# The last preparation steps of a two-layer graph network kernel moved into its first node pass

### What does this kernel compute?

```python
h = relu(layernorm(x))                         # 50000 x 256
deg = 1.0 + segment_sum(ones(E), dst)          # degree of each node
dinv = rsqrt(deg)
scaled = (h @ W + b) * dinv[:, None]
msg = segment_sum(scaled[dst], src)
x = x + (msg + scaled) * dinv[:, None]

h = relu(layernorm(x))                         # second layer:
tpw = mlp(edge_attr_16)                        # weights of every edge, 12500 x 4 x 64
# messages from h[src] and tpw, summed over dst; products, batch statistics over all nodes
x = x + normalised(products(messages) + h @ Wsc)
```

### Which lines change?

Preparation on VectorE stops after the degree, the masks' inputs and `alone`; the rest is spread over steps 2 to 6 of the node pass, TensorE's rank products over steps 3 and 5, and ScalarE's store of `node_tab` goes into its step 7. The first four groups of `x` are loaded ahead of the MLP's stores. `pace` lets the small transfers start once 8 groups are done, and then lets 10 of them go in every 3 groups, where it had allowed 3 in each group and the first 12 at once.

```diff
             def pace(n):
-                if n % 3 == 0 and n // 3 > 3:
-                    pool.wait_ge(p1["x1"].sem, 2 * (n // 3 - 3))
+                if n % 10 in (0, 4, 7):
+                    pool.wait_ge(p1["x1"].sem, 2 * (8 + n * 3 // 10))
...
             m = msg_tab[0:EDGES, :].rearrange("(p t) d -> p (t d)", t=T)
+            for k in range(4):
+                sp.dma_start(big[:, k, :], x_groups[0][k]).then_inc(x_in[k].sem, 16)
...
             def p1_step(s):                                  # sync engine
-                if s.live():
+                if s.live() and s.k >= 4:
...
-            pe.wait_ge(pre["has_dst"].sem, 1)
-            for k in range(J):
-                last = mm(bank[6][0:G, k:k + 1], has_dst[:, k * G:(k + 1) * G], ones[:, 0:1], start=True, stop=True)
-            last.then_inc(pre["in_column"].sem, 1)
-            mm(bank[5][:, 0:G * J], later[:, 0, 0:P], has_dst[:], start=True, stop=False)
-            pe.wait_ge(pre["in_column_sb"].sem, 1)
-            for k in range(J):
-                last = mm(bank[5][:, 0:G * J], in_column[:, k:k + 1].to_broadcast([G, P]), columns_later[:, k, :],
-                          start=False, stop=(k == J - 1))
-            last.then_inc(pre["rank"].sem, 1)
+            def rank_products(k):
+                if k == 3:
+                    ...                                       # the first five products above
+                if k == 5:
+                    ...                                       # the last four
...
                         last.then_inc(p1["xw"].sem, 1)
+                rank_products(s.k)                            # end of TensorE's p1_step
...
             s_act(deg[:], deg[:], ACT.Sqrt).then_inc(pre["root"].sem, 1)
-            act.wait_ge(pre["dinv"].sem, 1)
-            act.dma_start(node_tab..., of_node...).then_inc(pre["dinv_out"].sem, 16)
...
                     root(p1, "1", 0, s.slot(0, 2), J, s)      # end of ScalarE's p1_step
+                if s.k == 7:
+                    act.wait_ge(pre["dinv"].sem, 1)
+                    act.dma_start(node_tab..., of_node...).then_inc(pre["dinv_out"].sem, 16)
...
+            v.tensor_scalar(deg[:], ends, 1.0, None, ALU.add).then_inc(pre["deg"].sem, 1)
             v.tensor_scalar(has_dst[:], ends, 0.0, None, ALU.is_gt).then_inc(pre["has_dst"].sem, 1)
-            v.tensor_scalar(deg[:], ends, 1.0, None, ALU.add).then_inc(pre["deg"].sem, 1)
...
-            (alone * no_dst; reciprocal of w_src, * no_dst; copy of in_column; reciprocal of deg;
-             the rank from bank 5; dinv2; a wait for it)
+            def prepare_rest(k):                              # called in VectorE's p1_step
+                if k == 2:
+                    dve.wait_ge(pre["root"].sem, 1)
+                    link(v.reciprocal(dinv, deg[:]))
+                    link(v.tensor_tensor(dinv2[:], dinv, dinv, ALU.mult))
+                    link(v.tensor_tensor(alone[:], alone[:], no_dst[:], ALU.mult))
+                if k == 4:
+                    dve.wait_ge(pre["in_column"].sem, 1)
+                    v.tensor_copy(in_column[:], bank[6][0:G, 0:J]).then_inc(pre["in_column_sb"].sem, 1)
+                if k == 5:
+                    link(v.reciprocal(w_src, w_src))
+                    link(v.tensor_tensor(w_src, w_src, no_dst[:], ALU.mult))
+                if k == 6:
+                    dve.wait_ge(pre["rank"].sem, 1)
+                    ...                                       # the rank, in four operations on 128 x 392
```

More of the change, by code:

```diff
@@ L751, in _ @@
             mm(bank[4][:, 0:2 * P], zeros[:, 0:P], zeros[:, 0:2 * P], start=True, stop=False)
-            pe.wait_ge(pre["has_dst"].sem, 1)
-            for k in range(J):
-                last = mm(bank[6][0:G, k:k + 1], has_dst[:, k * G:(k + 1) * G], ones[:, 0:1], start=True, stop=True)
-            last.then_inc(pre["in_column"].sem, 1)
-            mm(bank[5][:, 0:G * J], later[:, 0, 0:P], has_dst[:], start=True, stop=False)
-            pe.wait_ge(pre["in_column_sb"].sem, 1)
-            for k in range(J):
-                last = mm(bank[5][:, 0:G * J], in_column[:, k:k + 1].to_broadcast([G, P]), columns_later[:, k, :],
-                          start=False, stop=(k == J - 1))
-            last.then_inc(pre["rank"].sem, 1)
+            def rank_products(k):
+                if k == 3:
+                    pe.wait_ge(pre["has_dst"].sem, 1)
+                    for c in range(J):
+                        last = mm(bank[6][0:G, c:c + 1], has_dst[:, c * G:(c + 1) * G], ones[:, 0:1], start=True,
+                                  stop=True)
+                    last.then_inc(pre["in_column"].sem, 1)
+                    mm(bank[5][:, 0:G * J], later[:, 0, 0:P], has_dst[:], start=True, stop=False)
+                if k == 5:
+                    pe.wait_ge(pre["in_column_sb"].sem, 1)
+                    for c in range(J):
+                        last = mm(bank[5][:, 0:G * J], in_column[:, c:c + 1].to_broadcast([G, P]),
+                                  columns_later[:, c, :], start=False, stop=(c == J - 1))
+                    last.then_inc(pre["rank"].sem, 1)
             def add_product(gram, n, a, b):
@@ L1014, in _ @@
             s_act(deg[:], deg[:], ACT.Sqrt).then_inc(pre["root"].sem, 1)
-            act.wait_ge(pre["dinv"].sem, 1)
-            act.dma_start(node_tab.rearrange("(g p j) a -> p g (j a)", p=P, j=J),
-                          of_node[:].rearrange("p (g j) a -> p g (j a)", j=J)).then_inc(pre["dinv_out"].sem, 16)
             def root(sm, which, k, a, n, s, d=0):
@@ L1072, in p1_step @@
                     root(p1, "1", 0, s.slot(0, 2), J, s)
+                if s.k == 7:
+                    act.wait_ge(pre["dinv"].sem, 1)
+                    act.dma_start(node_tab.rearrange("(g p j) a -> p g (j a)", p=P, j=J),
+                                  of_node[:].rearrange("p (g j) a -> p g (j a)", j=J)).then_inc(pre["dinv_out"].sem, 16)
             run_groups(act, 4, p1_step)
@@ L1319, in _ @@
                                         op1=ALU.mult))
[L1320 to L1333, removed]
@@ L1334, in _ @@
-            dve.wait_ge(pre["dinv"].sem, 1)
+            def prepare_rest(k):
[12 more added lines that the diff above has]
+                    dve.wait_ge(pre["rank"].sem, 1)
+                    v.tensor_scalar(of_node[:, :, 2], bank[5][:, 0:G * J], float(T), None, ALU.mult)
+                    link(v.tensor_copy(rank_hi[:], bank[5][:, 0:G * J]))
+                    link(v.tensor_scalar(rank_hi[:], rank_hi[:], 7, None, ALU.logical_shift_right))
+                    v.scalar_tensor_tensor(out=of_node[:, :, 2], in0=rank_hi[:], scalar=float(1 - EDGES),
+                                           in1=of_node[:, :, 2], op0=ALU.mult, op1=ALU.add).then_inc(pre["dinv"].sem, 1)
@@ L1378, in p1_step @@
                 kept = s.live(3) and s.even(3)
+                prepare_rest(s.k)
                 if s.live():
```

### What does the profiler show before the change?

The page is one execution under the profiler, slowest core; times in us unless marked ns, Lnnn a source line. Parts: engine busy times, 40 slices in busy tenths (PEclk is TensorE's granted clock), DMA queues, the critical chain, the costliest instruction groups (busy, mean ns, idle before and its releaser), DMA issues.

```text
span 2257.4 us, 53996 instructions
## 1 busy us (share of the span) xinstructions
PE 1790.1 (79%) x14344; PEld 1438.9 (64%) x14344; DVE 1782.6 (79%) x7827; ACT 1531.3 (68%) x3485; POOL 1096.1 (49%) x1064
## 2 busy tenths in 40 slices
PE   5986999999999889999957877849997777777000
PEld 3654777777777667777756666637886777777000
DVE  5775888888888677888668888848987999998554
ACT  3754777777767567878756666649996999999000
POOL 2105444444444357787657777654440212121566
PEclk9987999999999899999979999979998999999555
DMA  4694566566566457777646666557785888887775
GB/s 142 241 181 139 206 232 214 208 227 215 210 209 210 165 149 161 157 161 157 126 84 115 122 117 122 106 135 234 245 227 180 288 288 287 288 289 257 244 253 166
DMA packets 206640, 437.75 MB, mean 194 GB/s; under 512 B 49624, under 2 KB 87900, under 8 KB 206570
## 3 DMA queue, kind: packets, MB, share of 16 engines
q1 hardware_dynamic: 137018, 361.19, 46.6%
q0 software_dynamic: 56448, 74.95, 18.3%
q10 hardware_dynamic: 13104, 0.81, 1.2%
HBM read 220.18 MB, written 219.18 MB: 195 GB/s over the span
## 4 chain that ended last, share of the span: by engine, by line
PE 34%; issue 20%; ACT 15%; POOL 9%; DVE 7%; DMA 6%; SPq 5%; another core or an unknown queue 3%; ACTq 1%; DVEq 0%; POOLq 0%
PE bank L808 16%; ACT hb L1078 6%; PE bank L788 6%; POOL big L504 4%; POOL x_tab L515 3%; PE bank L804 3%; PE bank L767 2%; ACT ht L1227 2%; DVE st L1340 2%; POOL msg_tab L515 1%; PE bank L723 1%; DMA big<-x_tab,idx 1%; PE bank L741 1%; PE bank L734 1%
## 5 line engine op out<-in xcount | busy, mean ns | idle before, releaser
L808 PE MATMUL bank<-w_sb,ht 128*128 128x256 f32 x1568 | 401.7, 398 | 9.3 <-issue 9.1
L1340 DVE BATCH_NORM_STATS2 st<-big 128x6 f32<-128x256 f32 x882 | 315.3, 415 | 94.6 <-DMA big<-x_tab,idx 74.0
L808 PEld LDWEIGHTS bank<-w_sb,ht 128*128 128x128 f32 x1568 | 286.9, 193 | 89.7 <-issue 58.0
L788 PE MATMUL bank<-ident,hb 128*128 128x128 f32 x1568 | 212.7, 279 | 92.3 <-ACT hb L1078 75.1
L470 POOL DMA_INDIRECT node_edge<-node_tab,idx x196 | 188.8, 963 | 183.3 <-DVE x1b L1420 90.6
L504 POOL DMA_INDIRECT big<-x_tab,idx x196 | 194.0, 990 | 148.5 <-ACT h L1078 67.6
L788 PEld LDWEIGHTS bank<-ident,hb 128*128 128x128 f32 x1568 | 179.2, 143 | 123.0 <-issue 89.1
L560 POOL TENSOR_TENSOR big<-big,bias 128x256 f32<-128x256 f32 x98 | 72.0, 735 | 322.1 <-ACT hb L1078 284.0
L1039 ACT ACTIVATE hb<-big,rs 128x256 f32<-128x256 f32 x392 | 208.4, 594 | 20.6 <-DVE rs L1363 19.4
L1078 ACT ACTIVATE hb<-big,rs 128x256 f32<-128x256 f32 x392 | 214.1, 594 | 1.5 <-DVE rs L1363 1.4
L1050 ACT COPY ht<-bank 128x512 f32<-128x512 f32 x196 | 105.7, 589 | 148.5 <-PE bank L788 126.7
(11 more groups left out here) (247 smaller groups left out, 4414.3 us busy)
## 6 DMA issues: line engine op xcount, KB each, us to landing
big<-in_x_dram SPq DMA_DIRECT2D x97, 512.0 KB
x_tab<-x1b SPq DMA_DIRECT2D x97, 512.0 KB
big<-x_tab SPq DMA_DIRECT2D x97, 512.0 KB
out_dram<-x1b SPq DMA_DIRECT2D x97, 512.0 KB, 2.9
x_odd<-x1b SPq DMA_DIRECT2D x48, 512.0 KB
big<-x_odd SPq DMA_DIRECT2D x48, 512.0 KB
msg_tab<-zeros SPq DMA_DIRECT2D x50, 256.0 KB, 2.2
tpw_tab<-tpb SPq DMA_DIRECT2D x49, 256.0 KB, 2.0
```

The lines of the kernel that those rows point to most:

```text
L788: last = nc.tensor.transpose(bank[q][:, (2 * j + k) * P:(2 * j + k + 1) * P], hb[:, s.slot(2, 2), 2 * q + j, k * P:(k + 1) * P], ident[:])
L808: last = mm(y, ht[:, q, (2 * j + k) * P:(2 * j + k + 1) * P], w_sb[:, k, :], start=False, stop=(j == 1 and k == 1))
L1340: last = v.bn_stats(st[:, k, j, :], row)
```

### How fast was the old version?

| | before |
|---|---|
| time, median of 3 | 2256.05 us (2254.08 to 2265.23) |
| profiled execution, its own time | 2259.3 us |
| its span | 2257.4 us |
| TensorE busy | 1790.1 us (79%) |
| VectorE busy | 1782.6 us (79%) |
| ScalarE busy | 1531.3 us (68%) |
| GpSimd busy | 1096.1 us (49%) |
| TensorE mean granted clock | 0.921 |
| node pass, first to last store of its results issued | 166.1 to 792.9 us |

### Faster or slower?

The kernel now needs 2.0% more time.

The changed kernel takes 2297.71 us (median of 10 runs, 2292.71 to 2313.55), against 2254.16 us for the kernel before in the same comparison (10 runs). The ratio is 1.020, with a 95% interval of 1.017 to 1.022: it is slower, where a gain of 16 us was forecast. The profiled execution has a span of 2297.3 us.

The account below looks back on a forecast made before the run. TensorE was taken to bound the node pass at about 6.07 us a group, with the edge passes also waiting for the list. The pass gained about 20 us, the kernel 16: 2256 less 16, 2240 us, range 2224 to 2257.

Parts of the forecast that it names:

- The first transpose near 145.5 us, 11 us earlier, less 5 us for the early loads: Start of node pass: TensorE's first transpose moves from 156.8 to near 145.5 us; early loads ahead of stores cost 5 us.
- Moved work gives back 9 us: Node pass groups: rank products and some 9 us of VectorE work, moved into a pass with little slack, cost about 9 us.
- 23 us from the wait that vanishes: Early node pass: VectorE's 22.4 us wait for a store, reported only after 21 gathers, goes; 23 us saved.
- At most about seven gathers in a row when node_tab lands, 4 us, and nothing after: Node pass at node_tab's landing: the new pace has at most about seven gathers in a row, a smaller stall of 4 us.
- The list runs from 394 to 779 us, then gates: List of 98 scatters: starts near 394, ends near 779 us, after the node pass; first edge work near 784, before 800.6.
- The named way to a slower kernel: List chain slows to 4.2 us a pair, ends at 806, time 2262 us; no separate chance, slower overall 0.08.
- The node pass ends about 20 us sooner, the kernel is 16 us faster: End of node pass: last store, before at 792.9 us, about 20 us sooner; whole kernel 2256 less 16, 2240 us.

### Why was the prediction wrong?

The change spreads the last preparation over the first node pass (98 groups of 512 nodes), loads x early, and spaces 294 small transfers of GpSimd (196 gathers of node rows, 98 scatters that make a list) by a new rule, the pace: none before eight groups are done, then 4, 3 and 3 in three groups. It was forecast to take 2240 us and took 2297.7, 2.0% more than the kernel before.

**The main cause is the new spacing.** Put alone into the kernel before, it cost 37 us (2287.5 against 2250.1 us), where the whole change cost 43.6 (2297.7 against 2254.2). The rest of the change, of which the gain was expected, cost a little more: against the kernel with only the new spacing, the changed one issued the pass's last store at 814.8 instead of 810.4 us. The spacing acts on the path in two ways:

- *It makes runs.* Three gathers in a row cost the node pass nothing (two groups take 12.2 us with them and without). Four cost 1.4 us (a group of 8.6 instead of 7.2 us; about 3 us in the kernel before with only the new spacing), six 5.5 us on average, seven about 6 us (a group of 12.3 to 13.1 instead of 7.2, and the next one up to 1 us longer), and the 21 of the kernel before cost 22.4. The bunching is what counts: with the old rate of three a group, let go six at a time, the kernel took 2318 us instead of 2250. The new rule joins four and three into seven once in six groups, since groups end alternately 5.0 and 7.2 us apart. From group 9 to group 36 the pass lost 38 us. A part of this is TensorE's clock, which fell once the engine had stood idle: right behind a run of seven the granted clock had a mean of 0.80 over 8.5 us, and eight products took 3.37 us that took 1.99 later.
- *It begins late.* The first gather is at 222.8 us instead of 173.8, and the 98 gathers ahead of the list, slowed by their own runs' effect on the groups that release them, take 216 us instead of 191. So the list begins at 439.3 instead of 365.0. Its 98 scatters need 378 to 394 us from first to last in all eight kernels traced here. It ended at 826.1, behind the node pass, and the edge passes wait for both: VectorE waited 14.8 us for the last small transfer.

With three a group from the same late start, the node pass ended at 765.1 instead of 814.8 us, but the kernel gained only about 20 us (2275.9 us), as the edge passes then waited 38.1 us for the list. With three a group as soon as three groups are done, in the kernel before, there were no runs over three and the list began only 15 us later than before; the time was 2238 us against 2251.9. So 14 us were to be had without moving any preparation. Even there VectorE waited 17.5 us for the list; whether an earlier list gives more, no run shows.

The steps of the prediction in turn:

- *The first transpose near 145.5 us, 11 us earlier, less 5 us for the early loads.* Right in sum, 151.6 against 156.8, but by two misses that cancel. The loads cost the MLP stage 6 us (its end went from 140.9 to 147.2; with the loads put back it was 141.2), but they also bring x in time for the first group. With them put back the first transpose came at 150.9. Their net cost is 0.7 us at the first transpose and 1.5 us at the first store. I had counted the price and not what it bought, and even without that price the first transpose was far from 145.5 us.
- *Moved work gives back 9 us.* It gave back 4.5: against the kernel with only the new pace, the changed one led by 4.5 us at group 0 and by nothing at group 3. That counts only the early steps; the part in group 7 comes below.
- *23 us from the wait that vanishes.* Right in size: 22.3 us ahead at group 3, 23.5 at group 6, and with only the spacing changed 22.3 at group 3 too. The reason given, a store whose landing is reported late, is not shown: the releaser of that wait is not in the profile, and TensorE, too, ran only 13 instructions between 184 and 200 us.
- *At most about seven gathers in a row when node_tab lands, 4 us, and nothing after.* This is the step that failed. There were ten at the landing of the node table, and after them four runs of seven in the steady part, which the sum did not contain at all. Together with shorter runs they took 38 us. The rate was checked and the bunching was not, although the alternation of 5.0 and 7.2 us and the 1.26 us of a gather stood in the trace of the kernel before.
- *The store of node_tab inside the pass.* It was not priced. It took 27.4 us to land instead of 20.9, and group 7 took 12.6 us, of which VectorE waited 6.5 us for the landing of another store of the pass, issued 3 us behind this one. In all four traced kernels that make this store inside the pass, group 7 took 11.4 to 13.3 us and VectorE waited 5.3 to 7.2 us in it for that store; with only the pace changed it took 6.4, and the changed kernel stood 8.4 us behind that one at group 8. That the one store slowed the other is the likely reading; no run moves it alone.
- *The list runs from 394 to 779 us, then gates.* The mechanism and the length were right (387 us measured, 385 predicted). Its start was 45 us late, since the gathers began late and the pass that releases them was held: the 98 gathers ahead of it took 216 us, where ten in three groups of 6.07 us would make about 178. The named way to a slower kernel, a slower chain of scatters, was not what happened: a scatter and its gather took 4.0 us, as before.
- *The node pass ends about 20 us sooner, the kernel is 16 us faster.* The terms named for the pass (11 and 23 less 4, 9 and 5) make 16, not 20; and 98 pairs of 4.0 us from 394 us on end at 786, not 779. Neither slip is large beside the miss.

The store's landing and group 7, by the line of the store and the chain of waits of the changed kernel (the store of the odd group's rows, issued behind it, took 14 us to land), then VectorE's wait for that landing in the timeline:

```profile
L1080 ACTq DMA_DIRECT2D node_tab<-of_node x1: 410/410/410, 194.5 to 194.5; - x1
...
DMA to landing us min/median/max: 27.4/27.4/27.4
```

```profile
197.41 13.96 DMA x_odd<-x1b
```

```profile
211.50 0.16 DVE L1421 SCALAR_TENSOR_TENSOR rs<-mv,rs 128x4 f32<-128x4 f32 x1 [6.45 <-DMA x_odd<-x1b]
```

What stays open is what a run takes from the other engines. In a run of seven TensorE starts one product each 1.42 us from the fifth gather on, while gathers are issued each 1.26 us, and its idle time has no releaser in the profile. In the run of 21 of the kernel before the transfers moved only 1 GB/s between 184 and 200 us and their engines were busy 6% of the time, so it was not a large amount of data that held TensorE up there. Busy time by stretch of the kernel before (stretch, us, busy time and instructions of PE, PEld, DVE, ACT, POOL, then PEclk, DMA share, GB/s):

```profile
184.00:200.00 16.00, 4.69 (x13) 2.45 (x13) 0.00 (x0) 0.00 (x0) 12.24 (x13) 0.55 0.06 1
```

One guess is that the gathers hold up the delivery of instructions; no run isolates it. The Trainium skill ("DMA: Bandwidth & Descriptors", section "Queues, rings and completion order") says that each DMA engine goes round between the queues at packet granularity. The large transfers agree with that during a run of seven, at 254 GB/s; TensorE was busy only 1.55 us of the same 4.5 us.

### What carries over to other kernels?

A pace has two numbers, the rate and the longest run. Write out the release times against the actual, uneven times of the steps that release them, and look for places where one batch is still going when the next is allowed. Small transfers that form a serial chain have a length of their own (here 378 to 394 us): work back from the moment their result is needed to the latest start, before making them wait. And a transfer moved ahead or behind is priced in both stages, the one that it leaves and the one that it enters.

### What did the runs show of the hardware that was not expected?

The cost of a run of GpSimd's indirect gathers (128 rows of 12 bytes, issued 1.26 us apart) beside a busy TensorE: none for three in a row, 1.4 us for four (about 3 in another kernel), 5.5 for six, about 6 for seven, 22.4 for 21. The lower clock behind a run is in these figures: with runs of six the granted clock had a mean of 0.89 between 250 and 420 us, with runs of three 1.00. It is not bound to small rows. Eight gathers of rows of 1 KB for the first edge passes, issued right behind three small transfers while the node pass still ran, made one group of the kernel before last 17.4 us instead of 5.6. The timeline of TensorE in the kernel before shows the same beat there:

```profile
766.23 0.58 PE L808 MATMUL bank<-w_sb,ht 128*128 128x256 f32 x1 [1.07 <-issue]
767.66 0.59 PE L808 MATMUL bank<-w_sb,ht 128*128 128x256 f32 x1 [0.85 <-issue]
769.07 0.58 PE L808 MATMUL bank<-w_sb,ht 128*128 128x256 f32 x1 [0.82 <-issue]
770.50 0.59 PE L808 MATMUL bank<-w_sb,ht 128*128 128x256 f32 x1 [0.85 <-issue]
```
